# A rewritten order for the first stage of a graph network kernel, and its attention mask as sixteen 32x32 products

## The chip, the cores and the metric

The kernel runs on one core of a Trainium2 chip. The metric is the device time of one execution in microseconds, the median of several runs. TensorE (PE) multiplies matrices, VectorE (DVE) and ScalarE (ACT) work on elements, GpSimd (POOL) does the smaller rest, SyncE (SP) starts most of the transfers. Each engine takes its own instructions strictly in the order written; engines wait for each other by semaphores.

## The reference, cut to what matters

The input x has 64 batches of 128 nodes with 128 features; adj is a 128x128 matrix of zeros and ones, about 1.6% ones and a full diagonal.

```python
def _L0_gnn_ref(h, W, adj):              # attention, 4 heads of 32 features
    q, k, v = ...                         # h @ W
    mask = jnp.where(adj == 0, -jnp.inf, 0.0)
    scores = jnp.einsum('bhid,bhjd->bhij', q, k) / np.sqrt(HEAD_DIM) + mask
    attn = jax.nn.softmax(scores, axis=-1)
    return einsum('bhij,bhjd->bhid', attn, v)  # heads side by side
def _L1_gnn_ref(x, adj, ...):
    h = relu(einsum('ts,bsh->bth', adj, x @ Wg0 + bg0))
    h = relu(einsum('ts,bsh->bth', adj, h @ Wg1 + bg1))
    for p in range(1, 5):                 # an LSTM over windows of p nodes,
        ...                               # its last state replaces h at every p-th node
    return h
x = layernorm(x + _L0_gnn_ref(x, W, adj))
x = layernorm(x + _L1_gnn_ref(x, adj, ...))
```

## The kernel before

**Two stages.** The first stage takes the batches in 16 groups of four, so that most operations work on 128 partitions by 512 elements. For each group g it computes q, k and v (`queries`, `keys`, `values`), the scores of four heads and four batches (`scores`, into PSUM banks 0 to 3, one bank a head), a softmax, the attention output, the first layer norm (x1, stored to DRAM and read again later), and the two graph layers: y1 and h1, then y2 and h2. The second stage runs the LSTMs. It takes two units of eight batches at a time (chains c = 0 and 1, four pairs of units, i = 0 to 3) through eleven slots each: slots 0 and 1 are the window of one node, 2 and 3 that of two nodes, and so on. In a slot the gates I, F, G, O come from PE (`one_token`, `inputs`, `begin`, `finish`, and `half_hi`, `half_lo` for slot 2), ACT applies the nonlinearities, DVE makes cell and hidden state, and splits the hidden state into a high and a low part for PE's products.

**The first stage as a pipeline.** It runs in turns. In turn `it` each operation works on the group `it` minus the lag in the table `LAGS`: q, k, v have lag 0, the transposes of the probabilities t0 to t3 and the product with v (pv) lag 2, the transposes of its result (ot) lag 3, y1, h1 and y2 lag 5, h2 lag 6. PE takes them in the order of its `body`: h2, y1, q, k, v, t0 to t3, h1, ot, pv, y2, and then the scores of group `it`. DVE's order in a turn: maxima and shifts of the scores of the group before, with the additions of bias, the copy of v and the sums between them. Turns 7 to 14 are a loop on each engine (`iterations`). All other PSUM results of the first stage go through banks 4 to 7 in rotation, so that a use waits for the reader of the use four places earlier (`bank_free`).

**The softmax.** The mask is added by PE: the product of a bf16 identity with a bf16 matrix of 0 and -1e30, four copies of the mask side by side, opens each of the four score banks (L283, 128x128 by 512 columns); the 16 products of q and k (L289, 32 rows by 128 columns of the array each) add to it. DVE takes the maximum for each batch (`max_of`, L634, 4 a group), subtracts it into the SBUF tile `sc` (`shift`, L640, 4 a group), ACT writes the exponential to `pr`, DVE sums it (`sums`, L646, 4 a group).

**Precision.** q and k are products of split fp32 parts from group 3 on (`FIRST_SPLIT`, L307, six products a group), and plain fp32 products before (L304). POOL splits x.

**The seam.** After turn 16 a hand-written `drain` on each engine finishes groups 12 to 15. It holds the first `one_token` products of chain 0 (L360) and three of chain 1. All the rest of the LSTM of pair 0 stands behind the last step of the first stage: PE waits for all 16 h2, ACT and DVE for everything of the first stage (`phase1_over`). Then the loop `for i in range(n_pairs)` runs, whose order is fixed by hand; its part for i = 0 up to `finish(1, i, 3, "O")` on PE ends at about 245.3 us.

**Loads.** SP issues wq, the first x, and then nine constants, each on the same queue; DVE's first instruction waits for all nine.

## Time and profile before

| | us |
|---|---|
| median of 3 runs | 500.43 (500.39 to 500.54) |
| the profiled execution | 498.54 |
| its span, first to last instruction | 496.9 |
| PE busy | 459.7 (93%) |
| DVE busy | 413.2 (83%) |
| ACT busy | 377.8 (76%) |
| POOL busy | 121.6 (24%) |

Busy time is the sum over an engine's instructions. The span is 1.64 us shorter than the device time of the same execution, and that execution 1.89 us shorter than the median. Of the chain of work that ended last, 71% is PE's. An fp32 product shows as two records of PE, and a few records of PE are missing from the trace.

### The profile page before, as it was taken

What the parts mean: (1) busy time and instruction counts of PE and PEld (TensorE: products, weight loads), DVE (VectorE), ACT (ScalarE), POOL (GpSimd) and SP (SyncE); (2) the same over time, 40 slices, a digit from 0 to 9 for tenths busy, and PEclk for the clock granted to TensorE, in tenths of its full rate; (3) what the DMA queues carried; (4) which work ended last, traced back from release to release, by engine and by line L of the source; (5) the groups of instructions that cost most, each with busy time, mean ns of one, the idle gap of its engine ahead of it and who ended that gap; (6) DMA issues with size and microseconds to landing.
All of it is one profiled execution on the core that took longest, in us unless ns stands there. A gap on an engine that the chain in (4) does not pass through costs nothing.

```text
span 496.9 us, 10729 instructions
## 1 busy us (share of the span) xinstructions
PE 459.7 (93%) x3629; PEld 382.2 (77%) x3644; DVE 413.2 (83%) x1014; ACT 377.8 (76%) x764; POOL 121.6 (24%) x167
## 2 busy tenths in 40 slices
PE   6788999999999988977999999999999999999971
PEld 3566887888888776636899778998779987799961
DVE  2989999999999996554787898887998879988874
ACT  1466788888888887863777788878898777987764
POOL 1654544444444233110000133000230001320004
PEclk9899999999999999997999999999999999999995
DMA  5502321121111111100000001000101001010012
GB/s 154 170 23 66 106 66 65 65 65 65 63 63 63 44 44 65 42 1 0 2 0 2 1 1 42 2 2 1 42 3 42 1 2 42 2 44 1 2 43 84
DMA packets 10702, 19.81 MB, mean 40 GB/s; under 512 B 1568, under 2 KB 2464, under 8 KB 10656
## 3 DMA queue, kind: packets, MB, share of 16 engines
q1 hardware_dynamic: 8352, 15.03, 9.2%
q10 hardware_dynamic: 2304, 4.20, 2.2%
q8 instruction: 25, 0.41, 0.3%
q14 instruction: 21, 0.17, 0.1%
HBM read 10.83 MB, written 4.19 MB: 30 GB/s over the span
## 4 chain that ended last, share of the span: by engine, by line
PE 71%; ACT 11%; DVE 11%; issue 5%; DMA 1%; POOL 0%; ACTq 0%; DVEq 0%; SPq 0%; POOLq 0%
PE psum L1016 24%; PE psum L1018 17%; PE psum L1027 6%; PE psum L289 3%; DVE sc L640 3%; PE psum L349 3%; PE psum L356 3%; PE psum L307 3%; ACT pr L467 3%; PE psum L333 2%; ACT pt L473 2%; PE psum L283 2%; PE psum L325 2%; ACT h1a L497 2%; DVE mx L634 1%
## 5 line engine op out<-in xcount | busy, mean ns | idle before, releaser
L929 ACT ACTIVATE k_or_gates<-psum,b_lstm 128x256 f32<-128x256 f32 (+2 forms) x312 | 159.1, 562 | 37.3 <-PE psum L1018 24.4
L1016 PE MATMUL psum<-h_split,w_hi 128*128 128x256 f32 (+2 forms) x576 | 148.7, 320 | 1.9 <-DVE h_split L982 1.8
L1016 PEld LDWEIGHTS psum<-h_split,w_hi 128*128 128x128 f32 x576 | 102.8, 190 | 11.1 <-DVE h_split L982 2.3
L1018 PE MATMUL psum<-h_step_split,w_hi 128*128 128x256 f32 (+2 forms) x384 | 102.1, 328 | 4.7 <-DVE h_step_split L982 4.5
L1016 PE MATMUL psum<-h_split,w_lo 128*128 128x256 f32 (+2 forms) x288 | 87.6, 308 | 0.0
L1018 PEld LDWEIGHTS psum<-h_step_split,w_hi 128*128 128x128 f32 x384 | 67.2, 190 | 11.9 <-DVE h_step_split L982 5.9
L937 ACT ACTIVATE tanh_c<-cell 128x512 f32<-128x512 f32 (+2 forms) x88 | 45.0, 511 | 22.6 <-DVE cell L956 12.7
L1018 PE MATMUL psum<-h_step_split,w_lo 128*128 128x256 f32 (+2 forms) x192 | 59.5, 314 | 0.0
L1016 PEld LDWEIGHTS psum<-h_split,w_lo 128*128 128x128 f32 x288 | 54.9, 191 | 3.6 <-issue 2.4
L1587 POOL TENSOR_TENSOR h_split<-h_all,h_split 128x512 fp32r<-128x512 f32 x8 | 12.1, 1510 | 171.0 <-DVE h_split L982 171.0
L467 ACT ACTIVATE pr<-sc 128x512 f32<-128x512 f32 x64 | 38.8, 640 | 18.2 <-DVE sc L640 18.2
L634 DVE TENSOR_REDUCE mx<-psum 128x4 f32<-128x512 f32 x64 | 41.0, 682 | 6.2 <-PE psum L289 6.2
L640 DVE TENSOR_TENSOR sc<-psum,mx 128x512 f32<-128x512 f32 x64 | 40.9, 681 | 0.0
L646 DVE TENSOR_REDUCE den<-pr 128x4 f32<-128x512 f32 x64 | 40.4, 676 | 0.0
L1018 PEld LDWEIGHTS psum<-h_step_split,w_lo 128*128 128x128 f32 x192 | 36.3, 189 | 3.1 <-issue 2.2
L1027 PE MATMUL psum<-h_cols,w_in 128*128 128x512 f32 x78 | 37.4, 594 | 0.8 <-ACT k_or_gates L929 0.8
L975 DVE TENSOR_TENSOR h_step<-k_or_gates,tanh_c 128x256 f32<-128x256 f32 (+2 forms) x48 | 23.7, 495 | 14.7 <-ACT tanh_c L937 12.8
L473 ACT ACTIVATE pt<-psum 128x512 f32<-128x512 f32 x64 | 33.0, 605 | 2.3 <-PE psum L263 2.3
L263 PE MATMUL psum<-ident,pr 128*128 128x128 f32 x256 | 31.7, 274 | 2.2 <-ACT q_sb L478 0.9
L956 DVE TENSOR_TENSOR cell<-k_or_gates 128x512 f32<-128x512 f32 (+2 forms) x40 | 26.6, 666 | 8.5 <-ACT k_or_gates L929 7.5
L948 DVE TENSOR_TENSOR fc<-k_or_gates,cell 128x256 f32<-128x256 f32 (+2 forms) x48 | 23.6, 492 | 9.6 <-ACT k_or_gates L929 9.6
L263 PEld LDWEIGHTS psum<-ident,pr 128*128 128x128 f32 x256 | 28.4, 141 | 3.6 <-ACT k_or_gates L482 1.4
(92 smaller groups left out, 839.4 us busy)
## 6 DMA issues: line engine op xcount, KB each, us to landing
xt<-x_cols SPq DMA_DIRECT2D x16, 256.0 KB, 2.9
xr<-x_rows SPq DMA_DIRECT2D x16, 256.0 KB, 2.8
x_rows<-x ACTq DMA_DIRECT2D x16, 256.0 KB, 3.2
out<-out_sb SPq DMA_DIRECT2D x7, 512.0 KB, 2.6
w_raw<-w_ih SPq DMA_DIRECT2D x3, 256.0 KB, 3.4
w_raw<-w_hh SPq DMA_DIRECT2D x3, 256.0 KB, 3.8
out<-out_sb SPq DMA_DIRECT2D x2, 256.0 KB, 2.0
w_in<-w_ih SPq DMA_DIRECT2D x1, 256.0 KB, 4.4
```

The costliest lines, as they stand in the source:

```text
L263: mm = nc.tensor.transpose(to[:, h * D:(h + 1) * D], pr[:, m % 2, b, h * D:(h + 1) * D], ident[:])
L467: nc.scalar.activation(pr[:, m % 2, b, :], sc[:, b % 2, :], ACT.Exp).then_inc(exp_ready, 1)
L473: nc.scalar.activation(pt[:, b, :], of, ACT.Copy).then_inc(pt_ready, 1)
L634: nc.vector.tensor_reduce(mx[:, b, :], scores_of(b), AX.X, ALU.max).then_inc(max_ready, 1)
L640: nc.vector.tensor_tensor(sc[:, b % 2, :].rearrange("p (h k) -> p h k", h=HEADS), scores_of(b), mx[:, b, :].unsqueeze(2).to_broadcast([D, ...
L646: nc.vector.tensor_reduce(den[:, m, b * HEADS:(b + 1) * HEADS], pr[:, m % 2, b, :].rearrange("p (h k) -> p h k", h=HEADS), AX.X, ALU.add). ...
L929: nc.scalar.activation(gates[c][:, GATE[gate], 0:n], psum[:, BANK[c][GATE[gate]], 0:n], ACT.Tanh if gate == "G" else ACT.Sigmoid, bias=b_l ...
L937: nc.scalar.activation(tanh_c[c][:, 0:n], cell[c][:, 0:n], ACT.Tanh).then_inc(tanh_ready[c], 1)
L956: nc.vector.tensor_tensor(cell[c][:, 0:n], gates[c][:, GATE_I, 0:n], gates[c][:, GATE_G, 0:n], ALU.mult).then_inc(cell_ready[c], 1)
L1016: return nc.tensor.matmul(shaped(bank, slot)[:, batches], weights, h_view(h_split[c][:, x_part], slot)[:, batches], **flags)
L1018: return nc.tensor.matmul(bank, weights, h_step_split[c][:, x_part, 0:width(slot)], **flags)
L1027: nc.tensor.matmul(psum[:, BANK[c][GATE[gate]], 0:GW], w_in1[:, at:at + D], h2_cols[:, pair_cols(i, c, k)], start=True, stop=True).then_in ...
```

## The change

The first stage's order is a new one on every engine, and the turns are written out: no loop on the engines is left in it.

- The lags are now those of `LOOP_USES` (y1 6, h1 7, y2 8, h2 9, ot 4, pv 3, v 0, t 2, q and k 0), and in its order PE takes them; the scores of group `it - 1` stand after v. k and q stand at the end of a turn. A table of banks (`places`) replaces the rotation's arithmetic; the rotation itself stays.
- After 16 turns a hand-set list interleaves the rest of groups 7 to 15 with the LSTM of pair 0, both chains, down to slot 4 of chain 0 and slot 3 of chain 1. So the second stage's loop holds the part up to `finish(1, i, 3, "O")` for i > 0 only.
- `max_of`, `shift` and `sums` work on two batches at once (1024 elements a partition): six instructions of DVE a group where there were twelve. `shift` writes into `pr`, and the exponential is taken in place; `sc` is gone. The copies of y2 are ACT's throughout, and the residual additions of the first stage POOL's.
- The mask: each score bank is opened by four products of 32x32 tiles, 16 in all, each of 512 columns (the mask's 128 columns read four times over). Row group h of the array writes bank h, column group c its partitions 32c to 32c+31. The mask is laid out for that by the host (`adj_in_parts`). The wait for q and k stands behind the mask's products.
- `FIRST_SPLIT` is 1. POOL's splitting of the weights stands in turns 3 to 8. Four constants are loaded by SP, six others by ACT's queue.

```diff
-LAGS = {"q": 0, "k": 0, "v": 0, "t0": 2, "t1": 2, "t2": 2, "t3": 2, "pv": 2, "ot": 3, "y1": 5, "h1": 5, "y2": 5, "h2": 6}
+LOOP_USES = (("ot", 4), ("h1", 7), ("pv", 3), ("y1", 6), ("v", 0), ("t0", 2), ("t1", 2),
+             ("t3", 2), ("y2", 8), ("t2", 2), ("k", 0), ("q", 0), ("h2", 9))
...
+FIRST_SPLIT = 1
...
-                    pe.wait_ge(q_ready, g + 1)
-                    pe.wait_ge(k_ready, g + 1)
-                    need(pe, shifted, g * GB)
-                    for h in range(HEADS):
-                        nc.tensor.matmul(psum[:, h, :], ident_bf[:], mask_bf[:].rearrange("p b k -> p (b k)"),
-                                         start=True, stop=False)
...
+                    need(pe, shifted[1], g)
+                    for h in range(HEADS):
+                        of_head = slice(HD * h, HD * h + HD)
+                        for c in range(HEADS):
+                            nc.tensor.matmul(psum[HD * c:HD * c + HD, h, :], ident_bf[of_head, of_head],
+                                             mask_bf[of_head, c, :].unsqueeze(1).to_broadcast([HD, GB, D]),
+                                             start=True, stop=False)
+                    pe.wait_ge(q_ready, g + 1)
+                    pe.wait_ge(k_ready, g + 1)
...
-                    nc.vector.tensor_reduce(mx[:, b, :], scores_of(b), AX.X, ALU.max).then_inc(max_ready, 1)
...
+                    nc.vector.tensor_reduce(mx[:, pair], scores_of(pair), AX.X, ALU.max).then_inc(max_ready[pair], 1)
...
+                for it in range(TURNS):
+                    scaled_attention(it - 4)
+                    shift(it - 2, 1)
+                    add_h1_bias(it - 7)
+                    sums(it - 3, 0)
+                    x1_statistics(it - 4)
+                    copy_of_v(it)
+                    inverse_sums(it - 3)
+                    x1_moments(it - 4)
+                    sums(it - 2, 1)
+                    max_of(it - 1, 0)
+                    max_of(it - 1, 1)
+                    shift(it - 1, 0)
+                    add_h2_bias(it - 9)
```

**PE, one full turn.** Before, the turn that begins with h2 (L356); q_sb and k_or_gates are q and k, x is x1, y both y1 and y2:

```order
L356 MATMUL psum<-y,wg 128x512
L333 MATMUL psum<-adjt_sb,x 128x128 x4
L307 MATMUL psum<-x_parts,wqk_parts 128x512 x6
L325 MATMUL psum<-wq,xt 128x128 x4
```

and its end:

```order
L341 MATMUL psum<-wg,y 128x128 x4
L297 MATMUL psum<-ident,ot 128x128 x4
L272 MATMUL psum<-pt,v_sb 32x128 x16
L349 MATMUL psum<-adjt_sb,h1a 128x128 x4
L283 MATMUL psum<-mask_bf,ident_bf 128x512 x4
L289 MATMUL psum<-k_or_gates,q_sb 128x128 x16
```

After, a whole turn from its first instruction:

```order
L480 MATMUL psum<-ident,ot 128x128 x4
L539 MATMUL psum<-wg,y 128x128 x4
L441 MATMUL psum<-pt,v_sb 32x128 x16
L528 MATMUL psum<-adjt_sb,x 128x128 x4
L517 MATMUL psum<-wq,xt 128x128 x4
L460 MATMUL psum<-mask_bf,ident_bf 32x512 x16
L469 MATMUL psum<-k_or_gates,q_sb 128x128 x16
L428 MATMUL psum<-ident,pr 128x128 x12
L550 MATMUL psum<-adjt_sb,h1a 128x128 x4
L428 MATMUL psum<-ident,pr 128x128 x4
L492 MATMUL psum<-x_parts,wqk_parts 128x512 x6
L560 MATMUL psum<-y,wg 128x512
```

The products are the same, but for the mask's: 4 of 128x512 became 16 of 32x512, now between v and the scores, and the scores moved from the end of the turn into its middle.

**DVE, an early turn without the graph layers.** Before:

```order
L634 TENSOR_REDUCE mx<-psum 128x4 x2
L640 TENSOR_TENSOR sc<-psum,mx 128x512 x2
L634 TENSOR_REDUCE mx<-psum 128x4 x2
L653 COPY v_sb<-psum 128x512
L640 TENSOR_TENSOR sc<-psum,mx 128x512 x2
L646 TENSOR_REDUCE den<-pr 128x4
L666 TENSOR_TENSOR att<-psum,rden 128x512
L646 TENSOR_REDUCE den<-pr 128x4 x3
L659 RECIPROCAL rden<-den 128x16
L681 BN_STATS st<-res 128x6 x4
```

After:

```order
L1233 TENSOR_REDUCE mx<-psum 128x8 x2
L1239 TENSOR_TENSOR pr<-psum,mx 128x4x2x128
L1271 TENSOR_TENSOR att<-psum,rden 128x512
L1239 TENSOR_TENSOR pr<-psum,mx 128x4x2x128
L1248 TENSOR_REDUCE den<-pr 128x8
L1281 BN_STATS st<-res 128x6 x4
L1256 COPY v_sb<-psum 128x512
L1263 RECIPROCAL rden<-den 128x16
L1288 COPY tick<-tick 128x1
L1290 BN_AGGR mv<-st 128x2 x4
L1248 TENSOR_REDUCE den<-pr 128x8
```

The second shift of a group now stands in the next turn, with some 4 us of other work between it and the next maxima, in place of the order maxima, shifts, sums of one group in one turn.

**PE, the LSTM of pair 0 in slots 2 and 3.** Before (h_split and h_step_split are the split hidden states):

```order
L1016 MATMUL psum<-h_split,w_hi 128x512
L1016 MATMUL psum<-h_split,w_hi 128x256
L1016 MATMUL psum<-h_split,w_hi 128x512
L1016 MATMUL psum<-h_split,w_lo 128x512
L1016 MATMUL psum<-h_split,w_hi 128x512
L1018 MATMUL psum<-h_step_split,w_hi 128x512
L1018 MATMUL psum<-h_step_split,w_lo 128x512
```

After, the same stretch of slot 3 of chain 0:

```order
L580 MATMUL psum<-h_split,w_hi 128x512
L560 MATMUL psum<-y,wg 128x512
L539 MATMUL psum<-wg,y 128x128 x4
L582 MATMUL psum<-h_step_split,w_hi 128x512
L582 MATMUL psum<-h_step_split,w_lo 128x512
L528 MATMUL psum<-adjt_sb,x 128x128 x4
L550 MATMUL psum<-adjt_sb,h1a 128x128 x4
L539 MATMUL psum<-wg,y 128x128 x4
L582 MATMUL psum<-h_step_split,w_hi 128x512
```

Products of the graph layers (y, wg, adjt_sb, x, h1a) now stand between the products of the LSTM, where before only products of the LSTM followed each other.

## Rows read from the trace of the kernel before

**Rows 1.** The view by stretches: length, then each engine's busy time (instructions), clock, DMA.

```profile
4.00:17.62 13.62, 10.03 (x63) 6.00 (x64) 8.87 (x24) 4.24 (x8) 5.52 (x6) 1.00 0.51 144
17.62:58.81 41.19, 37.08 (x425) 28.63 (x429) 38.87 (x85) 27.20 (x55) 22.71 (x26) 0.96 0.23 76
58.81:93.92 35.11, 34.48 (x383) 28.18 (x385) 33.43 (x79) 28.55 (x57) 16.11 (x21) 1.00 0.21 69
93.92:175.79 81.87, 80.45 (x890) 65.76 (x896) 78.04 (x183) 69.00 (x134) 34.97 (x47) 1.00 0.20 65
175.79:234.00 58.21, 49.01 (x333) 35.05 (x333) 36.17 (x87) 40.17 (x72) 10.29 (x19) 0.94 0.09 33
234.00:245.30 11.30, 11.30 (x64) 10.00 (x63) 7.79 (x14) 8.54 (x16) 0.00 (x0) 1.00 0.00 1
245.30:496.90 251.60, 237.36 (x1479) 208.52 (x1478) 210.03 (x548) 198.78 (x427) 31.61 (x42) 0.98 0.05 18
```

**Rows 2.** The same view for PE alone: busy, clock, DMA share, GB/s.

```profile
17.90:21.90 4.00, 4.00 (x37) 0.57 0.68 249
222.60:234.00 11.40, 8.80 (x27) 0.70 0.00 0
```

**Rows 3.** PE's timeline, the early turns: start, length, what, idle before and releaser.

```profile
10.54 1.17 PE L289 MATMUL psum<-k_or_gates,q_sb 32*128 32x128 f32 x32
...
17.62 0.81 PE L283 MATMUL psum<-mask_bf,ident_bf 128*128 128x512 bf16 x3 [3.10 <-DVE sc L640]
...
93.92 1.17 PE L289 MATMUL psum<-k_or_gates,q_sb 32*128 32x128 f32 x32
```

**Rows 4.** PE's timeline, end of one full turn and start of the next.

```profile
113.62 0.60 PE L297 MATMUL psum<-ident,ot 128*128 128x128 f32 x4
114.15 1.08 PE L272 MATMUL psum<-pt,v_sb 128*32 128x128 f32 x32
115.38 1.13 PE L349 MATMUL psum<-adjt_sb,h1a 128*128 128x128 f32 x8
116.56 0.81 PE L283 MATMUL psum<-mask_bf,ident_bf 128*128 128x512 bf16 x3
117.30 1.17 PE L289 MATMUL psum<-k_or_gates,q_sb 32*128 32x128 f32 x32
118.40 1.13 PE L356 MATMUL psum<-y,wg 128*128 128x512 f32 x2
```

**Rows 5.** Groups by shape up to 190 us: busy us, mean ns of one, idle before.

```profile
L272 PE MATMUL psum<-pt,v_sb 128*32 128x128 f32 x488 | 16.7, 276 | 3.2 <-ACT pt L473 3.2
L283 PE MATMUL psum<-mask_bf,ident_bf 128*128 128x512 bf16 x49 | 13.2, 379 | 4.6 <-DVE sc L640 3.1 <-issue 1.0
```

**Rows 6.** Whom PE waited for from 176 to 234 us: sum, times, longest.

```profile
PE psum L1018 <- DVE h_step_split L982: 2.6, 1, 2.6
PE psum L1016 <- DVE h_split L982: 1.8, 1, 1.8
```

**Rows 7.** DVE's timeline: two early turns' first maxima, and two sizes of one operation.

```profile
39.55 1.25 DVE L634 TENSOR_REDUCE mx<-psum 128x4 f32<-128x512 f32 x2
...
49.23 1.26 DVE L634 TENSOR_REDUCE mx<-psum 128x4 f32<-128x512 f32 x2
...
103.34 1.86 DVE L646 TENSOR_REDUCE den<-pr 128x4 f32<-128x512 f32 x3
...
238.95 0.68 DVE L956 TENSOR_TENSOR cell<-k_or_gates 128x512 f32<-128x512 f32 x1
...
242.95 0.51 DVE L956 TENSOR_TENSOR cell<-k_or_gates 128x336 f32<-128x336 f32 x1 [0.46 <-ACT k_or_gates L929]
```

**Rows 8.** ACT's timeline at the seam.

```profile
189.64 1.66 ACT L515 ACTIVATE x<-res,nmr,rstd 128x128 f32<-128x128 f32 x4
...
197.30 1.28 ACT L929 ACT_TABLE_LOAD   x1
...
233.74 1.84 ACT L929 ACTIVATE k_or_gates<-psum,b_lstm 128x512 f32<-128x512 f32 x3 [5.32 <-PE psum L1018]
```

More of the change, by code:

```diff
@@ L19 @@
 MASKED = -1e30
-UNROLL = 4
 UB = 8
@@ L186, in bank @@
-            def bank(m, use):
-                return psum[:, GB + (m + LAGS[use] + USES.index(use)) % GB, :]
-            def bank_free(pe, it, use):
-                at = USES.index(use)
-                for back in range(GB, 4 * len(USES), GB):
-                    turn, earlier = divmod(at - back, len(USES))
-                    earlier = USES[earlier]
-                    if holds(it + turn, LAGS[earlier]):
-                        read, each, nth = readers[earlier]
-                        need(pe, read, (it + turn - LAGS[earlier]) * each + nth)
-                        return
@@ L201, in lagged @@
-            def lagged(it, j, lag):
-                return it - lag, (j - lag) % UNROLL
-            def iterations(eng, body):
-                begin = max(LAGS.values()) + 1
-                turns = (groups - begin) // UNROLL
-                for it in range(begin):
-                    body(it, it % UNROLL)
-                with eng.Fori(0, turns) as turn:
-                    for it in range(begin, begin + UNROLL):
-                        body(turn * UNROLL + it, it % UNROLL)
-                for it in range(begin + turns * UNROLL, groups + 1):
-                    body(it, it % UNROLL)
@@ L217, in slot_dmas, with absent, places, take @@
-            def slot_dmas(g, m):
-                return (g - m) * 8 + 16 * (m // 2)
+            def absent(g):
+                return not 0 <= g < groups
+            def places():
+                at, before, last = {}, {}, {}
+                def take(use, g, to):
+                    at[use, g], before[use, g] = to, last.get(to)
+                    last[to] = (use, g)
+                for it in range(TURNS):
+                    for n, (use, lag) in enumerate(LOOP_USES):
+                        if not absent(it - lag):
+                            take(use, it - lag, GB + (it + n) % GB)
+                for use, g, to in LAST_USES:
+                    take(use, g, to)
+                return at, before, last
@@ L221, in cols, with empty_bank, loaded @@
+            def empty_bank(pe, use, g):
+                left(pe, place_of[use, g], place_before[use, g])
+                return bank(use, g)
+            def loaded(g):
+                return 16 * (g // 2 + 1)
             def cols(g, width=GW):
@@ L253, in phase1_sync @@
+                for it in range(1, groups + XR_LAG):
+                    load_x(it)
+                    load_rows(it - XR_LAG)
+                    load_w(it - 2)
+                    if it == 8:
+                        sp.dma_start(w_in1[:], w_ih[:, 0]).then_inc(w1_in, 16)
                 for s in x1_kept:
@@ new lines, in vector_program @@
+                hidden(1, 0, 2)
+                high(1, 0, 2)
+                low(1, 0, 2)
+                dve.wait_ge(res_ready, groups)
+                dve.wait_ge(h1_mm, groups)
+                kept_part(dve, 0, 0, 3)
+                add_h2_bias(13)
+                input_part(dve, 0, 0, 3)
+                cell_of(0, 0, 3)
+                add_h2_bias(14)
+                hidden(0, 0, 3)
+                high(0, 0, 3)
+                low(0, 0, 3)
+                add_h2_bias(15)
+                cell_of(0, 0, 4)
@@ L1588, in first_lo @@
                                             ALU.subtract).then_inc(split_ready[c], 1)
+                pool.wait_ge(ones_ready, 1)
+                for it in range(TURNS):
+                    rest_of_x(it - 1)
+                    norm(it - 5)
+                    round_x(it)
+                    residual(it - 4)
+                    split_w(it - 3)
+                rest_of_x(15)
+                norm(11)
+                residual(12)
+                norm(12)
+                residual(13)
+                residual(14)
+                norm(13)
+                norm(14)
                 first_lo(0, 0)
+                residual(15)
                 first_lo(1, 0)
+                norm(15)
                 for i in range(1, n_pairs):
```

1347 lines of the change are left out of this document (714 added, 633 removed), and 7 rows, old and new, of the table LAST_USES.

## The prediction

> **What bounds the kernel now.** I read the view by stretches first, cut where the program changes character [rows 1]. From 93.92 to 175.79 us, seven full turns, PE is busy 80.45 of 81.87 us: 11.70 us a turn, of which 1.42 / 7 = 0.2 us are gaps between kinds of product that no order removes. DVE is busy 78.04 / 7 = 11.1 us a turn there, close behind. So the middle of the first stage is PE's own work. The same view shows where PE is not bound by itself. Before 93.92 us it idles 3.59 + 4.11 + 0.63 = 8.3 us, of which some 1.8 us are such gaps (nine turns), so 6.5 us could go. From 175.79 to 234 us it idles 58.21 - 49.01 = 9.2 us; less 0.6 us of gaps, 8.6 could go. Then from 234 us on it is busy without a break, and the LSTM behind 245.3 us is the same program in both kernels.
>
> Idleness costs twice. After the wait of 3.1 us at 17.62 us [rows 3] PE works 4.0 us at a granted clock of 0.57 [rows 2], which loses 4.0 x 0.43 = 1.7 us; after the waits of 1.8 and 2.6 us for the hidden states [rows 6] it works 8.8 of 11.4 us at a mean of 0.70 [rows 2], which loses 8.8 x 0.30 = 2.6 us. In all PE loses 6.5 + 1.7 = 8.2 us early and 8.6 + 2.6 = 11.2 us at the seam. These 19.4 us are what a better order can win; everything else is work.
>
> **The early turns.** They are bound by DVE: in the stretch from 17.62 to 58.81 us DVE is busy 38.87 of 41.19 us [rows 1], and one turn without graph layers takes it 49.23 - 39.55 = 9.68 us [rows 7]. The change halves the count of its maxima, shifts and sums. Three sums take 1.86 us and each 0.68 alone, so they start 0.59 to 0.60 us apart. For 176 elements more an operation grows by 0.68 - 0.51 = 0.17 us [rows 7], so 512 more cost 0.51 and one on 1024 elements takes 1.11 us where two took 1.20: 0.09 x 6 = 0.54 us a group, and such a turn falls to 9.15 us.
>
> I follow DVE's new order. The scores of group 0 come about 1.2 us later than at 10.54 us [rows 3], since the values of group 1 stand ahead of them; DVE starts on them at about 13.0. Three operations bring it to 16.3, the second shift to 17.4; only then may PE open the banks again, and the next scores are there at 19.8. Three operations: 23.1. Turn 3 has no attention output and no statistics yet, 9.15 - 1.8 = 7.35: 30.5. Turns 4 to 6 at 9.15: 57.9. Turns 7 and 8 have the bias of h1 too, 9.75 each: 77.4. Two operations, and with the mask the ninth scores start at about 80, where they started at 93.92 before [rows 3].
>
> PE cannot be much earlier than that. At its ninth scores it has left out, against before, three h2, three y2 and one h1, and has one v more. Net, that is six steps of four products of 128 columns or one of 512 in fp32. One such step, y2, fills 115.38 to the first mask product at 116.56 - 0.215 (one of its four records is missing [rows 4]), 0.96 us; I take 0.95 for each, 5.7 us of work put off. q and k of groups 1 and 2 in split parts save 0.7 us. Without any loss it would be there at 93.92 - 8.2 - 5.7 - 0.7 = 79.3. DVE's 80 is the bound and assumes that DVE never waits; the one wait for DVE before the second scores (2.4 us from 17.4) may bring the slow clock back, as at 17.62 before. I take 82.6, a loss of 3.3 where it was 8.2. That gains 4.9 us, and the split 0.7.
>
> **The full turns.** From there PE is bound again (10.6 us of DVE work against 11.7), so DVE's saving is hidden and a turn stays where it is but for the mask. Before, four products of 512 columns: three of them take 0.81 us at 0.38 each, so 0.215 us from start to start, 0.86 in all, and 0.1 us to the scores behind [rows 4, 5]. The trace of before has no 32x32 product. It has both halves of one (a record of theirs lasts 0.27 us [rows 5]): the scores use four row groups at once and start (1.17 - 0.27) / 31 = 0.029 us apart; the product with v uses four column groups at once and starts (1.08 - 0.27) / 31 = 0.026 us apart, where one alone would take 0.107 [rows 4]. So I take 15 x 0.029 + 0.215 = 0.65 us for the sixteen. To that comes one change of tiling more. Into the product with v it costs about 0.1 us, out of it 115.38 - 114.96 - 0.11 = 0.3 us (its last record starts at 114.15 + 1.08 - 0.27 = 114.96), out of the scores 0.1 us [rows 4]. That makes 0.85 to 1.05 us against 0.96: between 0.1 us saved and 0.1 us lost a group, 1.6 us over 16 groups either way. I take 0. This is the choice for full overlap; without any, the sixteen take 16 x 0.215 = 3.4 us, and that end is a rival below. The far end below is that PE waits less since the mask no longer waits for q and k; but in the full turns both are ready long before.
>
> The Trainium skill has a rule that speaks against the edit: "Mode switching requires drain", TensorEngine Tiling (Array Packing), under Key Properties. The rows agree in kind, with 0.1 to 0.3 us a switch. If every switch cost the 0.3 us, the mask would lose 1.6 us in all, and the time would be 489.4. The skill's TensorE: Matmul & The Clock Gate, Part 3, gives 10.6 times for sixteen 32x32 tiles packed four by four at 512 columns; nothing in the trace of before shows that shape.
>
> **The seam.** The old order has 8.6 us of PE waits in 176 to 234 us, most of it because one short chain runs alone: slots 1 to 3 of one LSTM chain with nothing between them cost 4.4 us [rows 6]; ACT itself idles 5.32 us before 233.74 [rows 8]. The new order puts y and h products of groups 9 to 15 between those slots, and runs both LSTM chains. What can be late next is ACT. From about 172 us its new list holds, up to the tanh of slot 3 of chain 1: three norms (4.9), three exponentials (1.5), eight h2 (8), six h1 (3.1), two ot and four pt (3), eleven copies of y (5.5), gates of four slots and more (26 of 512 elements at 0.6 from three in 1.84 [rows 8], four shorter at 0.45: 17), nine tanh (4.6), a table load (1.3 [rows 8]): 49 us. With no PE loss the seam would end at 245.3 - 8.2 - 11.2 - 0.7 + 3.3 = 228.5, which leaves ACT 56 us for 49. That is 87%: tight enough that a long norm (1.66 us [rows 8]) in front of a gate delays PE now and then. POOL's residual and norm for the last groups run beside. I take 4.2 us of loss in place of 11.2, a gain of 7.0; the bounds are 1 us (all waits covered) and 11 us (nothing won).
>
> **The sum.** 4.9 + 0.7 + 0 + 7.0 = 12.6 us. The seam ends at 232.7 in place of 245.3; the 251.6 us behind it stay. The profiled execution took 498.54, so 485.9; the median lies 1.89 us above it: 487.8 us, 2.5% faster.
>
> **Rivals.**
> 1. *The 32x32 products run one after another* (the four of a row group read different columns of the mask from the same 32 partitions). Each is then 0.215 us, 3.4 in place of 0.86. In the seven full turns and the last scores this adds 2.6 x 8 = 20 us, and in the early turns DVE has 4.4 us between its second shift and the next maxima against 0.2 + 3.4 + 1.2 = 4.8 for mask and scores: 0.35 x 7 = 2.5. The time is 487.8 + 22.5 = 510, slower. It turns from faster to slower where a mask takes 0.86 + 12.6 / 8 = 2.4 us. For it: bf16 columns come at twice the rate of the fp32 parts in the rows. Against it: at four column groups of 4-byte elements the product with v reads as many bytes a unit of time from one partition as this would [rows 4].
> 2. *The interleaved seam wins nothing*, since the engines wait in another pattern (ACT in its fixed order behind a norm or an h2). 487.8 + 7 = 495.
> 3. *Everything is covered*: early loss 1, seam loss 1, mask 1.6 us saved: 487.8 - 2.3 - 3.2 - 1.6 = 480.7.
> 4. *Small stalls in every full turn*: the scores now stand between v and t0, with h2's bank freed late by DVE. 1 us in each of seven turns gives 495 as well; with rival 2 it would be 502.
>
> **How the numbers follow.** Forecast (482 to 493) 0.70; rival 1, 0.08; rival 2 or 4 alone, 0.13; both together, 0.03, around no change; rival 3, 0.06. The range 481.5 to 496 takes in the forecast, rivals 2 and 4 alone and a part of 3, about 0.86. A measurement of this kernel can tell 0.2% (1 us) from no change. Faster: 0.70 + 0.13 + 0.06 = 0.89; slower: 0.08 and half of the both-together case, 0.095; same 0.015.
>
> **What would show it.** Ninth scores at 80 to 84 us. Sixteen mask products within 0.6 to 0.7 us, at starts of 0.03 us, against 0.2 us apart in rival 1. Full turns of 11.6 to 11.8 us with PE over 97% busy. PE's longest wait between 160 and 233 us below 1.5 us, no stretch of low clock there, and the first `finish(0, 0, 5, "F")` at about 233 us; the stretch behind it 251.6 us long. The prediction is wrong if the full turns lengthen, or if PE's waits at the seam add up to more than 8 us.

## The result and the profile after

| | before | after |
|---|---|---|
| median of the runs | 500.41 (498.94 to 500.54, 4 runs) | 474.01 (473.87 to 474.24, 4 runs) |
| ratio, 95% interval | | 0.9493 (0.9478 to 0.9508) |
| profiled execution, its span | 498.54, 496.9 | 473.87, 472.0 |

The change makes the kernel 5.1% faster, twice the 2.5% forecast, and the time lies 7.5 us below the range. The page of the changed kernel, busy times and the clock by slices:

```profile
PE 446.0 (94%) x3840; PEld 379.6 (80%) x3840; DVE 400.4 (85%) x909; ACT 381.1 (81%) x768; POOL 128.8 (27%) x173
...
PE   5698999999999999999999999999999999999961
...
PEclk9899999999999999999999999999999999999995
```

The view by stretches, cut at the second mask (19.44), the ninth scores (84.06), the sixteenth scores (161.77) and the seam's end, `finish(0, 0, 5, "F")` (221.26). It answers to [rows 1].

```profile
19.44:84.06 64.62, 61.91 (x874) 51.74 (x874) 62.62 (x109) 53.68 (x106) 43.23 (x52) 0.97 0.30 94
84.06:161.77 77.71, 76.93 (x1005) 65.47 (x989) 73.36 (x143) 69.15 (x135) 35.20 (x48) 1.00 0.24 71
161.77:221.26 59.49, 59.49 (x433) 46.21 (x418) 46.89 (x98) 54.79 (x97) 13.34 (x21) 1.00 0.07 25
221.26:472.00 250.74, 236.81 (x1478) 208.43 (x1476) 208.68 (x546) 198.69 (x427) 31.61 (x42) 0.98 0.05 18
```

The same view of before for PE alone (busy, clock, DMA share, GB/s), from its sixteenth scores to the same product of the seam:

```profile
175.79:245.58 69.79, 60.59 (x396) 0.95 0.08 27
```

The third line of after is the surprise: in the seam PE is busy 59.49 of 59.49 us, at the full clock, where before it idled 9.2 us and saw a mean clock of 0.95. It even holds more products than before (433 records against 396), those that the new lags put off. PE's waits from 4 to 222 us (sum, times, longest), but for two of 0.5 and 0.3 us before 14 us:

```profile
PE psum L517 <- DMA xt<-x_cols: 4.8, 1, 4.8
PE psum L460 <- DVE pr L1239: 3.0, 1, 3.0
PE psum L441 <- ACT q_sb L947: 1.4, 4, 0.7
PE psum L517 <- DVE att L1271: 1.0, 1, 1.0
PE psum L480 <- DVE h2a L1307: 0.8, 1, 0.8
```

The last of these is the only one behind the ninth scores (at 156 us). The waits for hidden states of [rows 6] are gone. One full turn of PE, from y2 to the next scores, answers to [rows 4]:

```profile
119.03 1.06 PE L550 MATMUL psum<-adjt_sb,h1a 128*128 128x128 f32 x8
119.92 0.60 PE L428 MATMUL psum<-ident,pr 128*128 128x128 f32 x4
120.28 1.64 PE L492 MATMUL psum<-x_parts,wqk_parts 128*128 128x512 f32 x6
121.76 1.02 PE L560 MATMUL psum<-y,wg 128*128 128x512 f32 x2
122.61 0.60 PE L480 MATMUL psum<-ident,ot 128*128 128x128 f32 x4
123.05 1.06 PE L539 MATMUL psum<-wg,y 128*128 128x128 f32 x8
124.03 1.08 PE L441 MATMUL psum<-pt,v_sb 128*32 128x128 f32 x32
125.05 1.16 PE L528 MATMUL psum<-adjt_sb,x 128*128 128x128 f32 x8
126.04 1.06 PE L517 MATMUL psum<-wq,xt 128*128 128x128 f32 x8
127.03 0.43 PE L460 MATMUL psum<-mask_bf,ident_bf 32*32 32x512 bf16 x16
127.39 0.84 PE L469 MATMUL psum<-k_or_gates,q_sb 32*128 32x128 f32 x20
```

Sixteen mask products lie within 0.43 us. A record of one lasts 0.385 us, so they start 0.045 / 15 = 0.003 us apart, and the scores start 0.36 us after the first of them, where four full products took 0.95 us. A full turn (scores at 116.56, 127.39) is 10.83 us long, 0.86 less than before.

### The profile page after: what moved, and what is told of

Same layout as the page of the kernel before. It is cut to its first block, busy times and chain, and to the rows that moved or that the text cites. A ratio compares the mean times of both kernels' runs of the same rounds, so it can differ in the third digit from the quotient of the medians.

```text
span 472.0 us, 10756 instructions
## 1 busy us (share of the span) xinstructions
PE 446.0 (94%) x3840; PEld 379.6 (80%) x3840; DVE 400.4 (85%) x909; ACT 381.1 (81%) x768; POOL 128.8 (27%) x173
## 4 chain that ended last, share of the span: by engine, by line
PE 83%; DVE 10%; issue 2%; ACT 2%; DMA 1%; POOL 0%; ACTq 0%; SPq 0%; DVEq 0%; POOLq 0%
PE psum L580 26%; PE psum L582 18%; PE psum L592 9%; PE psum L428 5%; PE psum L550 3%; PE psum L492 3%; PE psum L560 3%; PE psum L528 3%; PE psum L539 3%; PE psum L441 2%; PE psum L469 2%; PE psum L517 2%; DVE den L1248 2%; DVE pr L1239 2%; DVE mx L1233 2%
## 5 line engine op out<-in xcount | busy, mean ns | idle before, releaser
L592 PE MATMUL psum<-h_cols,w_in 128*128 128x512 f32 x96 | 45.9, 593 | 0.0
L941 ACT ACTIVATE pt<-psum 128x512 f32<-128x512 f32 x64 | 34.5, 598 | 13.4 <-PE psum L428 13.3
L933 ACT ACTIVATE pr<-pr 128x512 f32<-128x512 f32 x64 | 36.8, 622 | 3.3 <-DVE pr L1239 3.2
L1248 DVE TENSOR_REDUCE den<-pr 128x8 f32<-128x1024 f32 x32 | 38.4, 1199 | 0.6 <-ACT pr L933 0.6
L1239 DVE TENSOR_TENSOR pr<-psum,mx 128x1024 f32<-128x1024 f32 x32 | 38.7, 1215 | 0.0
L1233 DVE TENSOR_REDUCE mx<-psum 128x8 f32<-128x1024 f32 x32 | 37.6, 1214 | 0.0
L428 PE MATMUL psum<-ident,pr 128*128 128x128 f32 x256 | 34.8, 285 | 0.0
L428 PEld LDWEIGHTS psum<-ident,pr 128*128 128x128 f32 x256 | 29.5, 146 | 2.7 <-issue 0.5
```

The source lines that it names most:

```text
L428: mm = nc.tensor.transpose(to[:, h * D:(h + 1) * D], pr[:, g % 2, b, h * D:(h + 1) * D], ident[:])
L592: nc.tensor.matmul(psum[:, BANK[c][GATE[gate]], 0:GW], w_in1[:, at:at + D], h2_cols[:, pair_cols(i, c, k)], start=True, stop=True).then_in ...
L933: nc.scalar.activation(pr[:, g % 2, b, :], pr[:, g % 2, b, :], ACT.Exp).then_inc(exp_ready[b], 1)
L941: nc.scalar.activation(pt[:, b, :], bank(f"t{b}", g), ACT.Copy).then_inc(pt_ready[b], 1)
L1233: nc.vector.tensor_reduce(mx[:, pair], scores_of(pair), AX.X, ALU.max).then_inc(max_ready[pair], 1)
L1239: nc.vector.tensor_tensor(pr[:, g % 2, 2 * pair:2 * pair + 2, :].rearrange("p b (h k) -> p h b k", h=HEADS), scores_of(pair), mx[:, pair]. ...
```

## Experiments

Each was timed beside the kernel before on the same chip. The first three split the change into its parts. One caution for reading single profiles: in seven kernels whose programs begin nearly alike (the changed one and six of those below) the first scores lie anywhere from 11.46 to 12.52 us, so about 1 us of a difference in a start time can be the execution's and not the edit's; within one execution the full turns repeat to about 0.02 us.

**The loop written out.** The kernel before with its turns 7 to 14 as straight code:

```diff
-                with eng.Fori(0, turns) as turn:
-                    for it in range(begin, begin + UNROLL):
-                        body(turn * UNROLL + it, it % UNROLL)
+                for it in range(begin, begin + turns * UNROLL):
+                    body(it, it % UNROLL)
```

> The kernel before with its loop over turns 7 to 14 written out, nothing else. Theory A: the loop's branches and registers cost PE nothing that counts, 500 us within 0.5. Rival C (the 0.27 us by which a full turn shrank beyond the mask is the price of the loop and of waits on registers): 0.2 to 0.3 us a turn in eight turns, about 498 us.

Measured: 499.04 us (497.55 to 499.74), ratio 0.9994 (0.998 to 1.0007); full turns of 11.69 us, as with the loop. The loop costs nothing here: theory A.

**The new order with the old mask.**

```diff
-                        of_head = slice(HD * h, HD * h + HD)
-                        for c in range(HEADS):
-                            nc.tensor.matmul(psum[HD * c:HD * c + HD, h, :], ident_bf[of_head, of_head],
-                                             mask_bf[of_head, c, :].unsqueeze(1).to_broadcast([HD, GB, D]),
-                                             start=True, stop=False)
+                        nc.tensor.matmul(psum[:, h, :], ident_bf[:], mask_bf[:].rearrange("p b k -> p (b k)"),
+                                         start=True, stop=False)
...
```

Cut from the edit: VectorE lays the mask out as the kernel before does.

> The new order with the mask put in by four full products as before. Theory A (the sixteen small products are what my prediction mispriced: they take 0.36 us from the first to the scores where the four take 0.96): the full turns go from 10.83 to 11.4 us, seven of them and the last scores cost 0.6 us each, the early turns hide it behind DVE; 4.8 to 7 us slower than the changed kernel, 479 to 481 us. Rival B (the order alone gave nearly all, since DVE's 10.84 us a turn would bound the full turns anyway): at most 2 us slower, below 476.5.

Measured: 479.87 us (479.33 to 480.24), ratio 0.9614 (0.9592 to 0.9636). Full turn 11.33 us, ninth scores at 86.06, seam's end at 226.70. PE's timeline of this kernel:

```profile
129.52 1.06 PE L514 MATMUL psum<-wq,xt 128*128 128x128 f32 x8
130.41 1.03 PE L458 MATMUL psum<-mask_bf,ident_bf 128*128 128x512 bf16 x4
131.37 1.17 PE L466 MATMUL psum<-k_or_gates,q_sb 32*128 32x128 f32 x32
```

and its seam by stretches:

```profile
167.25:226.70 59.45, 59.45 (x418) 46.26 (x418) 46.42 (x96) 54.20 (x96) 13.31 (x21) 1.00 0.07 23
```

From v to the mask 0.89 us (0.99 in the changed kernel), from the mask to the scores 0.96 us (0.36): the small products save 0.60 and the change of tiling ahead of them costs 0.10, so 0.50 us a full turn. So the mask is worth 5.9 us in the new order, and the order alone some 19 us, with the same full seam. Theory A holds for the sum, but not in that VectorE hides the mask in the early turns: of the 5.4 us between the two profiled executions, 2.0 lie ahead of the ninth scores, 3.0 in the six full turns behind them.

**The small products in the old order.** The kernel before, turns written out, with the sixteen products and the mask laid out for them (one constant more to load; cut below).

```diff
-                        nc.tensor.matmul(psum[:, h, :], ident_bf[:], mask_bf[:].rearrange("p b k -> p (b k)"),
-                                         start=True, stop=False)
+                        of_head = slice(HD * h, HD * h + HD)
+                        for c in range(HEADS):
+                            nc.tensor.matmul(psum[HD * c:HD * c + HD, h, :], ident_bf[of_head, of_head],
+                                             mask_bf[of_head, c, :].unsqueeze(1).to_broadcast([HD, GB, D]),
+                                             start=True, stop=False)
```

> The old order, written out, with the sixteen 32x32 products for the mask (and its constant loaded as a tenth one). Theory A: PE's full turn falls from 11.70 by 0.6, but DVE's 11.1 us of work in twelve instructions for the softmax becomes the bound; about 0.5 us in ten turns, 4 to 6 us faster than the written-out old order, 494 to 496. If PE alone decided it would be 9.6 us. Rival B: the mask's price hardly counts, within 1.5 us of the written-out old order.

Measured: 491.87 us (491.53 to 493.62), ratio 0.9861 (0.9831 to 0.9891), 7.2 us less than the unrolled one. PE's timeline:

```profile
111.67 1.13 PE L352 MATMUL psum<-adjt_sb,h1a 128*128 128x128 f32 x8
112.73 0.43 PE L285 MATMUL psum<-mask_bf,ident_bf 32*32 32x512 bf16 x16
113.09 1.17 PE L292 MATMUL psum<-k_or_gates,q_sb 32*128 32x128 f32 x32
```

A full turn is 11.28 us, 0.41 less. From mask to scores it saves 0.59 us, as in the new order; y2 ahead of the mask takes 0.09 more to it, and the scores take 0.14 us more to h2 (1.25 against 1.11), for which no run shows the cause. The time lies below theory A's 494 to 496 us: A held VectorE for the next bound, but with PE 0.41 us a turn faster the full turns shrank by just that much. Of the 7.5 us between the two profiled executions, 0.9 come up to the first scores (10.54 against 11.48), 2.7 from there to the ninth, 2.9 in the seven full turns and 1.0 in the seam (69.9 against 70.9, and 69.8 in the kernel before), where the edit changes nothing. The mask pays in either order, so the two parts of the change are nearly independent.

**Which kind of tile.** In the new order, sixteen products of all 128 rows by 32 columns: they share the array four ways instead of sixteen.

```diff
-                            nc.tensor.matmul(psum[HD * c:HD * c + HD, h, :], ident_bf[of_head, of_head],
-                                             mask_bf[of_head, c, :].unsqueeze(1).to_broadcast([HD, GB, D]),
+                            nc.tensor.matmul(psum[HD * c:HD * c + HD, h, :], ident_bf[:, HD * c:HD * c + HD],
+                                             mask_bf[:].rearrange("p b k -> p (b k)"),
...
```

The mask is again laid out as in the kernel before (cut).

> The new order, the mask by sixteen products of all 128 rows by 32 columns of the array (four column groups, no row groups), 512 columns each. Theory A (products in different tiles share the array's time, so 16 of them four at a time take 16 x 0.215 / 4 = 0.86 us, as long as the four full products): within 1 us of the new order with the full mask. Rival D (a small product costs 0.026 to 0.03 us of issue, which I took from the rows of before): sixteen take 0.65 us, some 2 us faster than the full mask.

Measured: 480.75 us (480.05 to 481.45), ratio 0.9634 (0.9608 to 0.9659).

```profile
106.82 1.06 PE L516 MATMUL psum<-wq,xt 128*128 128x128 f32 x8
107.81 1.05 PE L459 MATMUL psum<-mask_bf,ident_bf 128*32 128x512 bf16 x16
108.78 1.17 PE L468 MATMUL psum<-k_or_gates,q_sb 32*128 32x128 f32 x32
```

As many instructions, but 0.97 us to the scores in place of 0.36. So the time goes by the share of the array that a product leaves to the others (16 x 0.215 / 4 = 0.86), not by the count of instructions. This is the run against my price of 0.029 us an instruction.

**Which neighbour.** The two loops over the sixteen products exchanged.

```diff
-                    for h in range(HEADS):
-                        of_head = slice(HD * h, HD * h + HD)
-                        for c in range(HEADS):
+                    for c in range(HEADS):
+                        for h in range(HEADS):
+                            of_head = slice(HD * h, HD * h + HD)
```

> The new kernel with the two loops over the sixteen small mask products exchanged, so that consecutive products keep the column group of the array and change the row group, where before they kept the row group and changed the column group. Theory A (all sixteen tiles of the array work at the same time, whatever the order): from the first mask product to the scores still 0.36 us, the whole within 0.5 us of the new kernel. Rival B (products of one column group write one strip of partitions and have to follow one another, or the row groups share a path for the data that comes in): the sixteen take 0.5 to 0.9 us, a full turn 11.0 to 11.4, the whole 2 to 8 us slower.

Measured: 473.90 us (473.02 to 474.15), ratio 0.9489 (0.9468 to 0.951), again 0.36 us to the scores and 10.83 us a turn. Theory A: the order among the tiles does not matter.

**The small products twice.**

```diff
-                    for h in range(HEADS):
+                    for first, h in [(first, h) for first in (True, False) for h in range(HEADS)]:
...
-                                             start=True, stop=False)
+                                             start=first, stop=False)
```

> The new kernel with the sixteen small mask products issued twice in a row, the second set onto the first: what more the whole takes is the price of sixteen of them by themselves, without the switch from full tiles to small ones and back. Theory A (they cost the array time of their 512 columns with sixteen at once): 0.22 to 0.36 us more in each of the seven full turns bound by TensorE, less or nothing in the early turns, which VectorE sets: 1.5 to 5 us slower than the new kernel, 475.5 to 479 us. Rival B (most of the 0.36 us from the first small product to the scores is the switch): under 0.15 us more a turn, within 1 us of the new kernel. Rival C (they follow one another): over 1 us a turn, 480 us or more.

Measured: 475.71 us (475.20 to 476.02), ratio 0.9525 (0.9504 to 0.9546): 1.7 us slower than the changed kernel.

```profile
127.98 0.65 PE L460 MATMUL psum<-mask_bf,ident_bf 32*32 32x512 bf16 x32
128.56 1.17 PE L469 MATMUL psum<-k_or_gates,q_sb 32*128 32x128 f32 x32
```

0.58 us for 32 against 0.36 for 16: the second sixteen cost 0.22 us, what one product of 512 columns takes (0.215 us, worked out from [rows 4, 5]). A full turn grows by as much, to 11.05 us. Theory A. Sixteen tiles really work at once; of the 0.36 us the other 0.14 are the passage to the scores.

**The seam taken apart.** In the programs of all engines the first pair's LSTM steps moved behind the first stage's last steps; the same products, no other edit. PE's part, cut:

```diff
                 first_layer_h(10)
-                pe.wait_ge(w1_in, 16)
-                taken_over(4)
-                one_token(1, 0, 0, "I")
                 second_layer_y(9)
...
+                second_layer_y(15)
+                second_layer_h(15)
+
+                pe.wait_ge(w1_in, 16)
+                taken_over(4)
+                one_token(1, 0, 0, "I")
```

> This is the new kernel with one thing changed: in the seam (the part written out after the loop of turns) every step of the LSTM's first pair stands behind every step that is left of the first stage, in the programs of all engines; the same products are issued. Theory A (the seam of the new order is fast because the LSTM's products fill TensorE while the first stage's last batches go round through the other engines): the seam, which took 59.5 us in the new kernel with TensorE busy all of it at the full clock, shows idle time of TensorE again, a stretch or more of lowered granted clock, and lasts 10 to 20 us longer, so 484 to 494 us in all; the turns before 161.8 us and the 250.7 us behind the seam stay as they are. Rival B (what shortens the seam is that less of the first stage is left when it begins, not the interleaving): under 3 us longer, 474 to 477 us.

Measured: 492.69 us (492.50 to 492.99), ratio 0.9865 (0.9842 to 0.9887): 18.7 us slower than the changed kernel. Sixteenth scores at 161.31, the seam's end, by the same product, at 240.05, and 250.65 us behind it. By stretches:

```profile
161.31:205.00 43.69, 34.98 (x310) 26.46 (x295) 26.16 (x63) 32.81 (x59) 9.86 (x19) 1.00 0.10 34
205.00:240.00 35.00, 30.09 (x125) 20.20 (x124) 22.05 (x35) 23.80 (x39) 2.92 (x2) 1.00 0.00 0
240.00:490.70 250.70, 236.63 (x1478) 208.21 (x1477) 208.77 (x546) 198.19 (x426) 31.62 (x42) 0.98 0.05 18
```

and what PE waited for most in the seam:

```profile
PE psum L580 <- DVE h_split L406: 3.1, 3, 1.7
PE psum L560 <- ACT y L966: 2.2, 3, 0.8
PE psum L528 <- DVE att L1273: 1.7, 1, 1.7
```

Theory A, but for one part: it expected a stretch of lowered clock, and the granted clock is 1.00 in the whole seam. There is a second thing in it. The seam is 78.7 us long in place of 59.5, but PE idles only 78.69 - 65.07 = 13.6 us of them, in 17 waits. At the full clock, with nearly the same records (435 and 433), it is busy 65.07 us against 59.49. So these 5.6 us are no work. Most of them fit what stands at the edges of a wait. At the one of 1.01 us that ends at 218.03, the last product before it is recorded at its full 0.28 us where in the stream the next starts after 0.12, and the first behind it takes 0.23 to the next in place of 0.12: 0.27 us for a wait, 4.6 us for 17 (an estimate from this one). Interleaving fills that too.

**Twelve instructions of VectorE.** Maxima, shifts and sums again of 512 elements each. The maxima:

```diff
-                    nc.vector.tensor_reduce(mx[:, pair], scores_of(pair), AX.X, ALU.max).then_inc(max_ready[pair], 1)
+                    for b in range(2):
+                        ins = nc.vector.tensor_reduce(mx[:, pair, :, b], scores_of(pair)[:, :, b, :], AX.X, ALU.max)
+                    ins.then_inc(max_ready[pair], 1)
```

> The new kernel with the maxima, the shifts and the row sums of each pair of batches issued as two instructions of 512 elements again instead of one of 1024, nothing else changed: 12 instructions of VectorE a turn in place of 6. Theory A: a full turn of the new kernel is bound by TensorE (99% busy, 10.83 us a turn) with VectorE close behind at about 10.5 us of work; six more instructions cost VectorE about 0.1 us each of fixed time, which brings it to 11.1 and makes it the bound: full turns of 11.1 to 11.2 us, early turns 0.4 to 0.6 us longer as well, in all 3 to 7 us slower than the new kernel (477 to 481 us). Rival B (VectorE has slack in every turn): full turns stay at 10.83 and the sum is within 1.5 us of the new kernel.

Measured: 476.42 us (476.08 to 476.56), ratio 0.9535 (0.9514 to 0.9557): 2.4 us slower than the changed kernel, between the ranges of A and B. Five full turns of it by stretches:

```profile
96.92:151.08 54.16, 54.16 (x716) 46.26 (x701) 54.16 (x132) 49.06 (x96) 26.92 (x36) 1.00 0.24 70
```

The full turns stay at 10.83 us, with VectorE now busy all of them; ninth scores are 1.8 us later (85.90), the sixteenth 2.7 us, of which 0.7 come in the last turn before the seam. So rival B holds in the full turns, theory A in the early ones, at about half my price for an instruction (1.8 us over seven turns of six instructions).

**The start.** Two edits at the first turns, for VectorE's first maxima (cut: VectorE's copy of the second group's values moves to the end of its turn, and two waits go with bias1):

```diff
-                    values(it)
+                    if it != 1:
+                        values(it)
                     scores(it - 1)
+                    if it == 1:
+                        values(it)
...
-                dve.wait_ge(degree_mm, 1)
-                nc.vector.tensor_scalar(bias1[:], psum[:, 0, 0:D], bg1[:, 0:1], None, ALU.mult).then_inc(bias1_ready, 1)
...
                 nc.vector.tensor_tensor(wqk_parts[:, 1, :], wq[:, 0:2 * D], wqk_parts[:, 0, :].bitcast(F32),
                                         ALU.subtract).then_inc(wqk_split, 1)
+                dve.wait_ge(degree_mm, 1)
+                nc.vector.tensor_scalar(bias1[:], psum[:, 0, 0:D], bg1[:, 0:1], None, ALU.mult).then_inc(bias1_ready, 1)
```

> The new kernel with two changes at its start alone. On VectorE the split of the query and key weights into their high and low part is moved ahead of the wait for the product of the degrees and of bias1. And in the second turn TensorE issues the first scores ahead of the second group's values, with VectorE's copy of those values at the end of its turn instead of ahead of the first maxima. Theory A (VectorE's first maxima, at 14.8 us, wait behind the copies of the values and the split, and all early turns are bound by VectorE, so what the first maxima gain the whole gains): first maxima at 12.7 to 13.8 us, 1 to 2.5 us faster in all, 471.5 to 473 us. Rival B (the early turns wait for the queries and keys of the next turn, which the weights' split and the load of x set, so that the first maxima come sooner and the second don't): within 0.5 us of the new kernel.

Measured: 471.18 us (470.78 to 471.35), ratio 0.943 (0.9412 to 0.9449). First maxima at 11.52 us (14.78 in the changed kernel), 2.8 us faster. Theory A, and a little more than it said.

**The start again.** On top of that (cut: VectorE splits the weights ahead of its wait for the six loads):

```diff
+                act.wait_ge(xt_in[0], 16)
                 for dst, src in ((bg0[:], b_g0), (bg1[:], b_g1), (wg0[:], w_g0), (wg1[:], w_g1),
...
                     shift(it - 2, 1)
+                    if it == 2:
+                        copy_of_v(1)
```

> The kernel of the run scores_first with two further changes at its start: ScalarE's six small loads wait until the first x has landed, with the split of the weights on VectorE ahead of its wait for them, and VectorE's copy of the second group's values stands behind the second shift of the first group instead of ahead of it. Theory A (TensorE's first product waits for x, which the six loads share the transfer with: 4.8 us, against 4.0 us in the kernel before; and all that the first shift gains the early turns gain): first product at 4.0 to 4.4 us, second scores 0.8 to 1.4 us sooner, 469.8 to 470.6 us. Rival B (the first scores wait for the mask and the biases, which arrive no sooner, the biases even later): within 0.4 us of scores_first, or slower.

Measured: 469.49 us (469.18 to 469.63), ratio 0.9401 (0.9384 to 0.9418), the fastest kernel here: 4.5 us below the changed one. But not for the reason I gave. TensorE's first product is at 3.90 us, about as expected. But the first scores are at 10.69 (10.28 in the run before): they wait for bias1, which waits for PE's product of the degrees, and that comes later since the four products ahead of it (L487) took 3.62 us in this execution and 2.53 in the other. The second scores are only 0.2 us sooner, where 0.8 to 1.4 were expected. The gain comes behind them. PE's timeline of scores_first:

```profile
16.79 0.44 PE L460 MATMUL psum<-mask_bf,ident_bf 32*32 32x512 bf16 x16 [1.97 <-DVE pr L1242]
17.16 1.21 PE L469 MATMUL psum<-k_or_gates,q_sb 32*128 32x128 f32 x32
18.30 3.54 PE L428 MATMUL psum<-ident,pr 128*128 128x128 f32 x16
...
26.38 1.17 PE L469 MATMUL psum<-k_or_gates,q_sb 32*128 32x128 f32 x32
```

and of this kernel:

```profile
16.60 0.44 PE L460 MATMUL psum<-mask_bf,ident_bf 32*32 32x512 bf16 x16 [1.37 <-DVE pr L1243]
16.97 1.17 PE L469 MATMUL psum<-k_or_gates,q_sb 32*128 32x128 f32 x32
18.07 2.00 PE L428 MATMUL psum<-ident,pr 128*128 128x128 f32 x16
...
24.71 1.17 PE L469 MATMUL psum<-k_or_gates,q_sb 32*128 32x128 f32 x32
```

The same sixteen transposes take 3.54 us in one and 2.00 in the other. Five microseconds of each from the mask on, by stretches, PE alone (busy, clock, DMA share, GB/s), scores_first:

```profile
16.80:21.80 5.00, 5.00 (x65) 0.66 0.17 59
```

and this kernel:

```profile
16.60:21.60 5.00, 4.96 (x70) 1.00 0.27 95
```

Behind a wait of 1.97 us the granted clock fell to the lower level (0.50) for a part of the stretch; behind one of 1.37 us it did not. The third scores are 1.7 us sooner, and this is the 1.7 us by which the kernel is faster than scores_first. The copy of v moved out of the way of the second shift shortened that wait.

That the shorter wait kept the clock up is not shown, though. The kernel before with its turns written out (old_order_unrolled) waits longer ahead of its second scores, and its clock stays:

```profile
18.64 1.02 PE L282 MATMUL psum<-mask_bf,ident_bf 128*128 128x512 bf16 x4 [3.18 <-DVE sc L639]
```

```profile
18.64:23.64 5.00, 5.00 (x51) 1.00 0.64 211
```

So does that of old_order_tiled_mask behind a wait of 2.88 us, while the kernel before fell behind 3.10 us with nearly the same program. The length of this wait alone does not decide; what does, no run tells. What is shown is the price: in the two profiled executions the same sixteen transposes differ by 1.5 us.

## Why the prediction was wrong

The direction was right, and so was the kind of gain in the early turns and the seam; the mask and the full turns, put at nothing, were not, and the size was half of what came. By stretches of the profiled execution, in us:

| | predicted | measured |
|---|---|---|
| to the ninth scores | 82.6 | 84.06 |
| six full turns (ninth to fifteenth scores) | 70.2 | 65.00 |
| fifteenth scores to the seam's end | 79.9 | 72.20 |
| behind the seam | 251.6 | 250.74 |

The four stretches are 12.3 us shorter in sum. The forecast of the median missed by 13.8 us, because it also took the median to lie 1.89 us above the profiled execution, and here it lies 0.14 above. These 1.75 us are scatter between executions and no part of the argument.

**The early turns: right but for 1.5 us.** Bound by VectorE, as said (busy 62.62 of 64.62 us); the pair operations start 1.13 us apart (1.11 taken from [rows 7]). I had the first maxima at 13.0 us; they came at 14.78, behind a wait for bias1, the weights' split and two copies of v. And the clock fell again after 3.00 us of waiting, 1.7 us lost between 19.40 and 24.30 (mean clock 0.65). The prediction named that as possible; in best_start's profile it did not come.

**The mask: the step that failed first.** The forecast put it at "I take 0"; it is worth 5.9 us. It took "15 x 0.029 + 0.215 = 0.65 us" and the passage to the scores besides for what is 0.36 with its passage. The 0.029 us between starts in [rows 4] was read as a price of issuing an instruction. It is a product's time shared by four: a record of a full transpose starts (0.60 - 0.27) / 3 = 0.11 us behind the one before (`ot` in [rows 4]), and a quarter of that is 0.028. Tiles that share the array sixteen ways start 0.003 us apart. column_tiles and tiles_twice are the two runs that show it. The Trainium skill had this number: its TensorE: Matmul & The Clock Gate, Part 3, "Measured speedup vs the span model", gives about 4 ns a tile, and the trace agrees: by it sixteen records of 0.385 us would span 0.385 + 15 x 0.004 = 0.445 us (an estimate), and they span 0.43. I quoted the 10.6 times of the same section and did not work the span out. Here it is 16 x 0.215 / 0.36 = 9.6 times with the passage to the scores, and 16 x 0.215 / 0.22 = 15.6 for the second set of tiles_twice.

The switch was overpriced as well. "Out of it 115.38 - 114.96 - 0.11 = 0.3 us" was no change of tiling: pv to its next product takes 1.23 us before and 1.02 after (124.03 to 125.05), where also a full-size product follows. So a passage out of pv costs 0.1 us there, and the 0.2 us more that was read belong to pv with y2 behind it; no run shows why. Into the small tiles it is 0.10 us. The Trainium skill's rule "Mode switching requires drain" (TensorEngine Tiling (Array Packing), Key Properties) agrees in kind with the 0.1 us; it is too little to speak against the edit.

Rivals 1 and 4 did not come: no product followed another, no full turn stalled.

**The full turns: gaps that an order does remove.** "0.2 us are gaps between kinds of product that no order removes" was wrong. new_order_full_mask has turns of 11.33 against 11.69 with the same products. Against the unrolled kernel of before, from the first product of a kind to the first of the next, pv takes 0.21 us less, h2 and v 0.11 each, ot 0.09 and y2 0.08; y1 takes 0.18 and h1 0.10 more. Net the order saves 0.36, and with the mask's 0.50 that makes 0.86 a turn, 5.2 us in six, priced at 0. The kinds are the same and only their neighbours changed, so the passage depends on which kind follows which; why one pair passes faster than another, no run tells.

**The seam: right in kind, short in size.** I left 4.2 us of loss; nothing is left but 0.8 us. ACT, which I feared, was busy 54.79 of 59.49 us and delayed nothing: against rival 2 stands seam_apart, where PE without the first stage's products between those of the LSTM idles 13.6 us. What the second chain alone gives was not tried. Of the 7.7 us by which this stretch beat the forecast, 3.4 are that, and 0.5 the mask. The other 3.8 us were in what I held for work. The gaps of the sort above are a part; and [rows 1] counted PE's busy time as work, where in a waiting stretch it isn't all work. seam_apart shows 5.6 us of such time for the same products; how much of the old seam's 60.59 was of this kind was not measured by itself, so the division of these 3.8 us stays open.

**Rival 3**, everything covered, 480.7 at a chance of 0.06, was the nearest. It had the whole seam, but 1.6 us for the mask and nothing for the full turns. VectorE's halved instruction count was hidden in the full turns, as the prediction said; it gives 2.4 us in the others.

## What to carry to other kernels

Price packed products by the share of the array they occupy, not by a start-to-start time read from others that were packed less: sixteen 32x32 products cost the time of one. Where a stretch of the bottleneck engine waits on a short chain, its busy time there overstates its work, so an order that interleaves another stage can gain more than the idle time shown. When a kernel begins by waiting, look at the granted clock behind the waits ahead of the first long stretch of products: where it fell here, sixteen transposes took 1.5 us more. And look at more than one kernel before naming the wait as the cause.

## What the hardware showed

- Sixteen 32x32 bf16 products of 512 columns take 0.22 us in a stream, as one does; 128x32 ones take 0.97 us with the passage behind them.
- Waits of 3.00 and 1.97 us ahead of the second scores were followed by about 5 us at a mean clock of 0.65 and 0.66, but waits of 1.37, 2.88 and 3.18 us in three other kernels by none; in seam_apart the clock stayed at 1.00 through 13.6 us of idleness in pieces of up to 1.7 us.
- A cast of 256 elements a partition took VectorE 0.28 us in best_start, where GpSimd was idle, and 1.14 us in the changed kernel, while GpSimd worked on x. Rows of VectorE and of GpSimd in the changed kernel:

```profile
12.07 1.14 DVE L1220 CAST wqk_parts<-wq 128x256 fp32r<-128x256 f32 x1
```

```profile
11.79 1.27 POOL L1661 TENSOR_TENSOR x_parts<-xt,x_parts 128x512 fp32r<-128x512 f32 x1
```

  The cast ends 0.15 us after GpSimd does (13.21 and 13.06), as if it had waited for it. So it does in the six other kernels that leave it in this place: it takes 1.14 to 1.35 us and ends 0.14 to 0.16 us after GpSimd's instruction, wherever that lies. In scores_first, where it stands ahead of GpSimd's first split, it takes 0.29 us. The Trainium skill says that the two engines share a pair of ports, which an instruction holds as "an exclusive lock" while the other blocks (SBUF — State Buffer, SBUF: two separate sides). The rows agree in kind; the page ties it to certain forms of VectorE's instructions, and no row shows which form this cast has. VectorE's row sums beside GpSimd's work are not slowed (1.19 us at 57.22 us, beside `x_parts`, and 1.22 at 20.60 beside nothing).
